# Two-layer FFN with routing on one core: the start of the program rebuilt around the order in which the first product needs its data

**Trace summary.** One profiled execution on the slowest core, in us unless ns is written; L12 is line 12 of the kernel. 1 busy time (PEld: TensorE's weight loads), 2 busy tenths in 40 slices (PEclk: granted clock), 3 DMA queues, 4 the chain that ended last, 5 costly groups with the idle time before them and its releaser, 6 DMA issues.

```text
span 469.4 us, 6303 instructions
## 1 busy us (share of the span) xinstructions
PE 462.6 (99%) x2108; PEld 381.7 (81%) x2108; DVE 290.4 (62%) x486; ACT 137.1 (29%) x224; POOL 22.0 (5%) x31
## 2 busy tenths in 40 slices
PE   8999999999999999999999999999999999999997
PEld 5778888888888888888888888888888888888886
DVE  4994465744467646689459544766445574556864
ACT  5521125211132213445252112432112421143331
POOL 3720000000000000000022000000000000000000
PEclk9999999999999999999999999999999999999999
DMA  7940013240024200340022100242000000003002
GB/s 257 280 136 2 0 39 96 84 140 0 0 68 125 77 1 0 90 119 19 0 91 70 65 0 0 68 133 67 0 0 0 0 1 0 0 0 90 1 0 89
DMA packets 27506, 25.90 MB, mean 55 GB/s; under 512 B 3297, under 2 KB 26849, under 8 KB 27489
## 3 DMA queue, kind: packets, MB, share of 16 engines
q1 hardware_dynamic: 24896, 23.08, 16.0%
q10 hardware_dynamic: 2320, 2.11, 1.3%
q0 software_dynamic: 272, 0.53, 0.3%
HBM read 23.61 MB, written 2.10 MB: 55 GB/s over the span
## 4 chain that ended last, share of the span: by engine, by line
PE 95%; DVE 2%; DMA 1%; SPq 0%; issue 0%; ACT 0%; DVEq 0%
PE turn L605 61%; PE acc L605 33%; DMA w_raw<-in_L_cond_shared_up_dram 1%; PE acc L656 1%; DVE w_lo L427 1%; PE acc L691 0%; DVE h_lo L454 0%; DVE xT_lo L434 0%; SPq L231 0%; DVE h_hi L452 0%; DVE xb L592 0%; PE acc L732 0%; DVE h L447 0%; ACT w_hi L319 0%; SPq L227 0%
## 5 line engine op out<-in xcount | busy, mean ns | idle before, releaser
L447 DVE SCALAR_TENSOR_TENSOR h<-act,gain,turn 128x512 f32<-128x512 f32 x96 | 71.6, 746 | 132.0 <-PE turn L605 123.4
L605 PE MATMUL turn<-xT_hi,w_lo 128*128 128x512 f32 x384 | 149.8, 390 | 0.0
L605 PE MATMUL turn<-xT_hi,w_hi 128*128 128x512 f32 x384 | 149.4, 389 | 0.0
L605 PE MATMUL turn<-xT_lo,w_hi 128*128 128x512 f32 x384 | 149.4, 389 | 0.0
L336 ACT ACTIVATE act<-turn 128x512 f32<-128x512 f32 x96 | 57.2, 598 | 269.6 <-PE turn L605 269.6
L605 PEld LDWEIGHTS turn<-xT_hi,w_lo 128*128 128x128 f32 x384 | 72.1, 188 | 15.3 <-issue 0.3
L605 PEld LDWEIGHTS turn<-xT_lo,w_hi 128*128 128x128 f32 x384 | 72.1, 188 | 14.9
L605 PEld LDWEIGHTS turn<-xT_hi,w_hi 128*128 128x128 f32 x384 | 72.1, 188 | 14.8
L605 PE MATMUL acc<-h_hi,w_lo 128*128 128x512 f32 x192 | 75.6, 394 | 1.0 <-DVE h_lo L454 1.0
L605 PE MATMUL acc<-h_hi,w_hi 128*128 128x512 f32 x192 | 74.8, 389 | 0.0
L605 PE MATMUL acc<-h_lo,w_hi 128*128 128x512 f32 x192 | 74.7, 389 | 0.0
(11 more groups left out here) (98 smaller groups left out, 265.9 us busy)
## 6 DMA issues: line engine op xcount, KB each, us to landing
w_raw<-n_L_cond_skill_gate_dram SPq DMA_DIRECT2D x16, 256.0 KB, 3.0
w_raw<-in_L_cond_skill_up_dram SPq DMA_DIRECT2D x16, 256.0 KB, 3.5
w_raw<-n_L_cond_skill_down_dram SPq DMA_DIRECT2D x16, 256.0 KB, 3.6
x_raw<-in_x_dram SPq DMA_DIRECT2D x4, 512.0 KB, 5.6
w_raw<-_L_cond_shared_gate_dram SPq DMA_DIRECT2D x8, 256.0 KB, 4.1
w_raw<-in_L_cond_shared_up_dram SPq DMA_DIRECT2D x8, 256.0 KB, 5.0
w_raw<-_L_cond_shared_down_dram SPq DMA_DIRECT2D x8, 256.0 KB, 5.2
f_raw<-in_L_ffn_W_dram SPq DMA_DIRECT2D x4, 512.0 KB, 4.1
```

The source lines that it names most:

```text
L447: ve.scalar_tensor_tensor(h32[:, s, :], act[:, s, :], gain[:, bass.ds(b * STEPS + j, 1)], turn[:, 2 * s + 1, :], ALU.mult, ALU.mult).then_ ...
L605: ins = pe.matmul(o, l, r, start=start and i == 0, stop=stop and i == len(passes) - 1, skip_group_check=True)
```

**Timings so far.**

| what | value |
|---|---|
| time, median of 3 runs | 471.32 us (471.08 to 472.26) |
| span of the profiled execution | 469.4 us |
| TensorE matmul busy | 462.6 us, 99% of the span |
| VectorE, ScalarE, GpSimd busy | 290.4, 137.1, 22.0 us |
| h on VectorE: product, high part, low part (mean) | 746, 448, 716 ns |
| low part of one weight piece on VectorE (mean) | 707 ns |
| low parts of one half of x on VectorE, second batch element | 1.29 us |
| eight turns of x on TensorE, at 234.47 and at 238.21 us | 1.04 us each |
| warm-up, eight matmuls of 512 columns | 3.60 us |
| DMA share and rate, 5.7 to 7.8 us | 1.08, 364 GB/s |

**Computes.**

```python
def reference(x, cond_8, ...):                      # x is 2 x 1024 x 256, cond_8 is 2 x 8
    def _gemma_mlp(x, gate_w, up_w, down_w):        # 256 -> 1024 -> 256
        g = jnp.einsum('bsh,hi->bsi', x, gate_w)
        u = jnp.einsum('bsh,hi->bsi', x, up_w)
        return jnp.einsum('bsi,ih->bsh', jax.nn.gelu(g, approximate=True) * u, down_w)
    # layer 1: one shared MLP and, for each batch element, the two of eight experts chosen by cond_8
    rw = softmax(cond_8); w, sel = top_k(rw, 2); w = w / w.sum(axis=-1, keepdims=True)
    moe = sum of w[e] * _gemma_mlp(x, skill_gate[e], skill_up[e], skill_down[e]) + _gemma_mlp(x, shared_...)
    # layer 2: one of eight experts, chosen by the last token; 256 -> 512 -> 256, then Wo
    sel = argmax(softmax(gelu(moe[:, -1, :] @ Wp1 + bp1) @ Wp2 + bp2))
    h = gelu(moe @ W1[sel] + b1[sel])
    ffn = moe + 0.3 * ((h @ W2[sel] + b2[sel]) @ Wo + bo)
    return x + ffn
```

**Change tried.** Half 1 of x is loaded in four DMAs instead of one, each turned as soon as it is there; the layout in PSUM follows the order of arrival, and each pair of blocks is split by itself. The first gate piece is issued on ScalarE's DMA queue. Half 0 is loaded after the up and down pieces of the first chunk, and turned and cleared behind the second tile. The first tile's passes are ordered hi by hi, lo by hi, hi by lo, each with its own wait. ScalarE runs a GELU on a seed at the very start. The routing moves behind the second tile, on both engines. Chunk 1 is split after tile 0 and chunk 2 after tile 1 of a step, instead of after tile 15 of the step before and after tile 1. GpSimd adds the bias to x only after the sixth gate product of a batch element. TensorE's loop over the first two steps is written out instead of looped, and the second batch element takes the same path. (`route_max` and `route_weights` hold the routing instructions of before, unchanged but for the counts they wait on; declarations of semaphores are left out.)

```diff
+    XS = TH + 2
...
+        x1_bank = acc[:, 1, :, :].rearrange("p h (k n) -> p h k n", k=KH)
...
-            def load_x(b, t):
-                sp.dma_start(x_raw[:, t * TH:(t + 1) * TH, :],
-                             x_v[b, :, t * TH:(t + 1) * TH, :]).then_inc(x_loaded[t], 16)
+            def load_x1(b):
+                for i in range(TH):
+                    sp.dma_start(x_raw[:, TH + i, :], x_v[b, :, TH + i, :]).then_inc(x1_loaded[i], 16)
+
+            def load_x0(b):
+                sp.dma_start(x_raw[:, 0:TH, :], x_v[b, :, 0:TH, :]).then_inc(x0_loaded, 16)
...
             shared = (shared_gate, shared_up, shared_down)
-            load_x(0, 1)
-            load_piece(0, 0, shared_gate)
-            load_x(0, 0)
+            load_x1(0)
             load_piece(0, 1, shared_up)
             load_piece(0, 2, shared_down)
+            load_x0(0)
             for c in range(1, CHUNKS):
...
                 with sp.If(b < B - 1):
-                    sp.wait_ge(x_transposed, 4 * b + 4)
+                    sp.wait_ge(x_transposed, XS * (b + 1))
                     sp.wait_ge(xb_ready, 4 * b + 4)
                     following = nc.s_assert_within(b + 1, 0, B - 1, skip_runtime_bounds_check_because="the If's condition")
-                    load_x(following, 1)
-                    load_x(following, 0)
+                    load_x1(following)
+                    load_x0(following)
                     for c in range(CHUNKS):
                         load_chunk(c, shared, STEPS * b + 2)
...
-            pool.wait_ge(x_loaded[0], 16)
+            pool.wait_ge(x0_loaded, 16)
...
             with pool.Fori(0, B) as b:
+                pool.wait_ge(gate_done, TILES * STEPS * b + 6)
                 for t in (1, 0):
-                    pool.wait_ge(x_loaded[t], 16 * b + 16)
+                    if t:
+                        for i in range(TH):
+                            pool.wait_ge(x1_loaded[i], 16 * b + 16)
+                    else:
+                        pool.wait_ge(x0_loaded, 16 * b + 16)
...
+            sc.dma_start(w_raw[:, 0, 0:KH, :], shared_gate[:, 0:CW].rearrange("(k p) n -> p k n", p=P)
+                         ).then_inc(w_loaded[0][0], 16)
             sc.dma_start(logit[:, :, :], cond_8.partition_broadcast(P)).then_inc(cond_loaded, 16)
-            sc.wait_ge(route_neg, 1)
-            for b in range(B):
-                last = sc.activation(prob[:, b, :], logit[:, b, :], ACT.Exp, bias=neg[:, b:b + 1])
-            last.then_inc(route_exp, 1)
+            sc.wait_ge(table_seed, 1)
+            sc.activation(seed[:, 1:2], seed[:, 0:1], ACT.Gelu_apprx_tanh)
+
+            def route():
+                sc.wait_ge(route_neg, 1)
+                for b in range(B):
+                    last = sc.activation(prob[:, b, :], logit[:, b, :], ACT.Exp, bias=neg[:, b:b + 1])
+                last.then_inc(route_exp, 1)
...
-            def split_x(b, t):
+            def split_x1(b):
+
+                for i in range(0, TH, 2):
+                    cols = slice(i * P, (i + 2) * P)
+                    sc.wait_ge(x_transposed, XS * b + i + 2)
+                    sc.activation(xT_hi[:, 1, :, cols], x1_bank[:, i // 2, :, :], ACT.Copy).then_inc(x_hi_done, 1)
+
+            def split_x0(b):
 
                 for k in range(KH):
-                    sc.wait_ge(x_transposed, 4 * b + 2 * (1 - t) + k + 1)
-                    sc.activation(xT_hi[:, t, k, :], acc[:, t, k, :], ACT.Copy).then_inc(x_hi_done, 1)
+                    sc.wait_ge(x_transposed, XS * b + TH + k + 1)
+                    sc.activation(xT_hi[:, 0, k, :], acc[:, 0, k, :], ACT.Copy).then_inc(x_hi_done, 1)
...
+            def head(b, j, n):
+                tile(b, j, n)
+                split_chunk(b, j, n + 1)
+
             def step(b, j, last=False):
-                for n in range(TILES):
+                for n in range(LAG, TILES):
                     tile(b, j, n)
-                    if n in (1, 3):
-                        split_chunk(b, j, (n + 3) // 2)
-                    if n in (13, 15):
+                    if n == 3:
+                        split_chunk(b, j, 3)
+                    if n == 13:
                         if last:
                             with sc.If(b < B - 1):
-                                split_chunk(b, j + 1, (n - 13) // 2)
+                                split_chunk(b, j + 1, 0)
                         else:
-                            split_chunk(b, j + 1, (n - 13) // 2)
+                            split_chunk(b, j + 1, 0)
...
-            split_x(0, 1)
-            sc.sem_inc(w_hi_done, 1)
+            split_x1(0)
+            sc.wait_ge(w_hi_done, 1)
             split_piece(0, 0, 0, 1)
-            split_x(0, 0)
             split_piece(0, 0, 0, 2)
-            split_chunk(0, 0, 1)
             with sc.Fori(0, B) as b:
+                head(b, 0, 0)
+                head(b, 0, 1)
+                split_x0(b)
+                with sc.If(b < 1):
+                    route()
                 with sc.Fori(0, STEPS - 1) as j:
                     step(b, j)
+                    for n in range(LAG):
+                        head(b, j + 1, n)
                 step(b, STEPS - 1, last=True)
...
                 with sc.If(b < B - 1):
-                    split_x(b + 1, 1)
-                    split_x(b + 1, 0)
+                    split_x1(b + 1)
...
             ve.memset(zeros[:, :], 0.0).then_inc(zeros_ready, 1)
+            ve.memset(seed[:, 0:1], 0.0).then_inc(table_seed, 1)
             ve.sem_inc(h_done, AHEAD)
             ve.sem_inc(out_ready, 4)
-
-            ve.wait_ge(cond_loaded, 16)
-            for b in range(B):
-                ve.max(top[:, b, :], logit[:, b, :]).then_inc(route_dve, 1)
-            ve.wait_ge(route_dve, B)
-            ve.tensor_scalar(neg[:, :], top[:, :, 0], -1.0, None, ALU.mult).then_inc(route_neg, 1)
...
+            ve.tensor_copy(w_hi[:, 0, 0:KH, :], w_raw[:, 0, 0:KH, :]).then_inc(w_hi_done, 1)
+            split_piece(0, 0, 0, 0)
+            split_x1(0)
+            ve.memset(gain[:, :], 1.0).then_inc(route_dve, 1)
             split_piece(0, 0, 0, 1)
-            split_x(0, 0)
-
...
-            ve.wait_ge(routed, 1)
             split_piece(0, 0, 0, 2)
-            split_chunk(0, 0, 1)
+            ve.wait_ge(route_dve, 1)
             with ve.Fori(0, B) as b:
+                head(b, 0, 0)
+                head(b, 0, 1)
+                with ve.If(b < 1):
+                    route_max()
+                split_x0(b)
+                with ve.If(b < 1):
+                    route_weights()
                 with ve.Fori(0, STEPS - 1) as j:
                     step(b, j)
+                    for n in range(LAG):
+                        head(b, j + 1, n)
                 step(b, STEPS - 1, last=True)
...
                     if i == 2:
                         with ve.If(b < B - 1):
-                            split_x(b + 1, 1)
+                            split_x1(b + 1)
                     ve.wait_ge(sum_done, 4 * b + i + 1)
...
-                with ve.If(b < B - 1):
-                    split_x(b + 1, 0)
...
+            def turn_x1(b):
+
+                for i in range(TH):
+                    pe.wait_ge(x1_loaded[i], 16 * b + 16)
+                    for k in range(KH):
+                        last = pe.transpose(x1_bank[:, i // 2, k, i % 2 * P:(i % 2 + 1) * P],
+                                            x_raw[:, TH + i, k * P:(k + 1) * P], ident[:, :])
+                    last.then_inc(x_transposed, 1)
+
+            def turn_x0(b):
+
+                pe.wait_ge(x0_loaded, 16 * b + 16)
                 for k in range(KH):
                     for i in range(TH):
-                        last = pe.transpose(acc[:, t, k, i * P:(i + 1) * P],
-                                            x_raw[:, t * TH + i, k * P:(k + 1) * P], ident[:, :])
+                        last = pe.transpose(acc[:, 0, k, i * P:(i + 1) * P],
+                                            x_raw[:, i, k * P:(k + 1) * P], ident[:, :])
                     last.then_inc(x_transposed, 1)
...
+            def first_gate_up(b):
+
+                ready_w = PIECES * CHUNKS * STEPS * b
+                for part, ready, free in ((0, gate_done, gelu_done), (1, up_done, h_done)):
+                    pe.wait_ge(free, TILES * STEPS * b + 1)
+                    if part == 0:
+                        pe.wait_ge(x_hi_done, 4 * b + KH)
+                    pe.wait_ge(w_hi_done, ready_w + part + 1)
+                    for k in range(KH):
+                        pe.matmul(turn[:, part, :], w_hi[:, 0, part * KH + k, 0:P], xT_hi[:, 1, k, :],
+                                  start=k == 0, stop=False, skip_group_check=True)
+                    pe.wait_ge(w_split, ready_w + part + 1)
+                    for k in range(KH):
+                        pe.matmul(turn[:, part, :], w_lo[:, 0, part * KH + k, 0:P], xT_hi[:, 1, k, :],
```

(105 more changed lines are left out.)

**Predicted.** The prediction took TensorE to bound the kernel, with a win possible only at the program's start. 2.5 saved - 1.0 for VectorE - 0.2 for the clock = 1.3 us saved, giving 470.0 us, range 468.7 to 471.5.

**Effect.** Change in run time: +0.78%.

The changed kernel takes 475.41 us (median of 4, 474.98 to 476.36), the kernel before beside it 471.79 us: a ratio of 1.0078 (95% interval 1.0059 to 1.0097), slower by about 3.7 us. The spans of the two profiled executions, 473.2 and 469.4 us, differ by 3.8 us, so the traces hold the whole loss.

A forecast was written before the change was run, and what follows sets the result against it.

The forecast's parts named there:

- the second batch element would gain or lose nothing: Second batch element, after the start: the prediction said that it and the tail gain nothing.
- The first product at 7.4 us: Program start, TensorE: first gate product at about 7.4 instead of 9.38 us, 2.0 us earlier.
- x and the first weights would land by about 6.3: Program start, loads: x's second half and the gate weights, the same 768 KB at the same rate, land by about 6.3.
- 0.2 us for the low clock: Program start, TensorE: the first matmuls may still run at the low clock, taken as 0.2 us lost.
- The forecast's other side: First tiles: gaps between x's four pieces keep the clock low, routing waits add up to 3 us; ends at 472.0 us.
- 2.5 us saved on TensorE by the fourth tile: Start, TensorE: the fourth tile is reached near 18.2 instead of 20.72, saving 2.5 us.
- 1.0 us lost to VectorE: Before up of tile 4: h of tile 2 is done near 24.3, TensorE wants its buffer near 23.3; 1.0 us lost.
- the forecast 18.2 us: Start of the fourth tile on TensorE, claimed near 18.2 instead of 20.72 us.
- 14.1 (10.2 to 24.3): VectorE's start: first h near 10.2, about 12 us of work plus 1.2 us stretching, h of tile 2 done near 24.3.
- 23.3: Up product of tile 4: the time near which TensorE wants the buffer of h of tile 2.
- 1.3 us saved there: Sum for the rebuilt start: 2.5 - 1.0 - 0.2 = 1.3 us saved.

**Why the prediction was wrong.**

**The main cause, and the step that failed.** The forecast said that the second batch element would gain or lose nothing. It lost 2.5 us, two thirds of the measured 3.7 us. The change writes out TensorE's loop over the first two steps, so that the loop over batch elements grows from 762 matmuls and as many weight loads to 1050 of each. On the way back to its top TensorE then stood idle for 2.53 us, and the instructions were transferred again: 20 transfers instead of 6, 12 of them in the second batch element, where the kernel before had none. With this loop alone put back, the changed kernel took 471.12 us, 0.9987 of the kernel before; with this line alone changed, the old kernel took 474.17 us, 1.0051. With the batch loop written out as well, so that nothing goes back, it took 472.15 us, 0.9997, and the idle time was gone though the program was longer still. The prediction costed the moved instructions and passed over the one change that moves none. The Trainium skill, "Runtime: NRT & Kernel Launch", section "Instruction fetch mechanics", says that TensorE's instruction memory holds 2048 instructions, that it is filled in blocks of 16 KiB ahead of a straight run, and that a taken branch must wait for a transfer if its target is outside the current window of two blocks. The trace fits the 2048 and the blocks: 14 more transfers carried 0.23 MB, 16 KB each, and 762 + 762 = 1524 lies below that figure and 1050 + 1050 = 2100 above it. It does not fit the window of two blocks: the body of 1524 was gone back to without idle time and without a transfer. The exact threshold was not tried. The section also says that kernels prefer full unrolling. Here the measurement decides: writing out the inner loop alone cost 2.53 us of idle time in the changed kernel and 1.37 in the old one, and the shorter body went back without any; with the outer loop written out as well there was no idle time either.

**The first product at 7.4 us, because x and the first weights would land by about 6.3: off by 0.8 us.** It started at 8.24. The first gate weights did come earlier, 4.23 instead of 6.36 us, but x's last piece could be turned only from 6.92; before, the whole half was there at 5.71. In the profiles of five variants with the same loads it was turned from 6.18 to 6.48 and the first product started from 7.49 to 7.82, so a part of the 0.8 us is scatter. Nothing here separates the four smaller loads from the second queue that shares the rate with them.

**0.2 us for the low clock: off by about 1.5 us.** The first tile's twelve matmuls took 4.45 us instead of 2.72, with a granted clock of 0.63 between 8.2 and 12.8 us. TensorE had been idle for 1.03 us before the last piece of x and for 0.87 us before the first product. With four matmuls of zeros in these gaps the granted clock of that stretch was 1.00 and down of tile 2 began 1.87 us earlier, of which the first product's earlier start, 7.49 instead of 8.24, explains 0.75. That the gaps bring the low clock is likely but not shown: with the loop alone put back and no filling, the profile also had 1.00, after gaps of 0.23 and 0.87 us, while the kernels with the batch loop written out too and with the routing moved had 0.63 and 0.66, after gaps of 0.78 and 0.64 us ahead of the last piece and 0.88 ahead of the first product. Over whole executions the mean granted clock was 0.999 or more in five of five with loop, routing and filling together, and in seven of ten with the loop alone put back. The forecast's other side named this way and gave it too little weight.

**2.5 us saved on TensorE by the fourth tile, 1.0 us lost to VectorE: the wait was foreseen, the saving did not come.** In the changed kernel the fourth tile (tile 3) started at 20.53 instead of the forecast 18.2 us, because of the two points above. The wait for VectorE came where it was forecast, and its size was close: from 20.53, tile 3, the down product of tile 1 and gate of tile 4 (2.72, 1.36, 1.36) lead to 25.97, and up of tile 4 started at 27.31, so 1.3 us were lost instead of 1.0. VectorE's work from its first h to the end of the third took 14.2 us (12.98 to 27.16), where the forecast had 14.1 (10.2 to 24.3). But the forecast had a slip there: by its own rows the buffer is wanted at 18.2 + 5.44 = 23.6 and not at 23.3, so its 1.0 should have been 0.7. And 0.69 us of VectorE's 14.2 were idle time behind the routing for which the profile shows no releaser, a term that the forecast did not have. With the routing moved behind tile 5 TensorE's wait was gone. With loop, routing and clock put right together, the fourth tile started at 18.48, down of tile 2 at 25.12 instead of 27.55, and the kernel took 469.14 us, 0.9945: the 2.5 us were there to be had.

**What the end of the start showed.** The forecast had 1.3 us saved there; measured were 1.2 to 1.36 us lost. The misses against the forecast's terms, 0.8 + 1.5 + 0.3 = 2.6 us, account for it. Even without the stall at the second batch element, the rebuilt start as it stands earned no time that could be told from the old one (0.9987, 0.9969 to 1.0005).

**What to carry to other kernels.**

A loop that is written out cost nothing here while the code ran on, but ask where it goes back: an outer loop whose body has outgrown what the engine keeps paid 1.4 to 2.5 us at its return, and the profile shows it as idle time put down to "issue" or to a releaser that was done long before, beside a rise in instruction transfers. When a first product is brought forward to the arrival of its data, look at the gaps that this leaves on TensorE and at the clock behind them: in the changed kernel's profile the low clock cost the first tile 1.7 us, more than the 1.1 us by which its start was earlier. And work that is moved off the start of one engine's queue should go behind the next tile that another engine is waiting for, not in front of it.

**What the runs showed of the hardware.**

- Going back to the top of TensorE's long loop took 2.53, 2.51 and 2.23 us of idle time in three profiles (the changed kernel, and with the gaps filled or the routing moved), and 1.37 us in the old kernel with the loop written out; code that ran on without going back had its 17 transfers hidden.
- That idle time can cost a second time. After 2.23 and 2.51 us of it the granted clock was 0.57 and 0.50 between 240 and 244 us in two profiles, and the first tile behind it ran for part or all of its length at 1.2 instead of 2.4 GHz; in the changed kernel's own profile, after 2.53 us, it stayed at 1.00. The Trainium skill, "TensorE: Matmul & The Clock Gate", Part 1, calls the lower clock the default that activity releases. The start goes with that without proving it: 0.63 in the changed kernel and 1.00 with its gaps filled, but also 1.00 in the profile with the loop alone put back.
- The executions of these kernels scatter: with the routing moved alone, ten lay between 471.27 and 476.10 us, at mean granted clocks of 1.000 and 0.989; with loop, routing and filling together, five lay within 0.8 us. The clock does not explain all of it: with the loop alone put back, the slowest of ten, 473.48 us, had a mean granted clock of 0.999.
